# A convolution, attention and expert kernel: the last chunk's normalization, the gate's maximum, the expert weight buffers and the final loads of the closing stage are rearranged

## The diff under test

1. **Last chunk.** For the last chunk of the last image the reload (`ln`) is dropped. `g1` transposes straight from the slot of `XR` in which `FAd` made the sum, and waits for that sum (`s_y2`).
2. **Gate maximum by chunks.** A new DVE step `g5c` takes the maximum over 512 columns behind each `g4`, for all four images; `g5` takes the maximum of these eight numbers.
3. **Ten weight buffers.** `WG[7]` is now `E2N` ("e_and_minus_max"), `WG[8]` is half of `E1` ("e_twice") and half of `XP` ("normed_tokens_second_and_probs"), `WG[9]` is `VT`. They are filled behind `g10`, behind the store of `p` and the transposes `g11`, and behind `g12`. Groups 10 to 15 are refills.
4. **Final inputs.** `YF` and `PF` stand in other buffers; the counts are 7, 9, 10 and 12 groups, and the loads for images 2 and 3 are issued only when the expert outputs have been stored (`s_eo`).

```diff
@@ plan: gate(b)
-            residual_load(("g1", b, ch))
-            statistics("g1", b, ch, [("SP", "ln", "g1", b, ch)] + idle, ring)
+            if (b, ch) == (BATCH - 1, NCH - 1):
+                source = ("DVE", "FAd", b, 1, PER - 1)
+            else:
+                residual_load(("g1", b, ch))
+                source = ("SP", "ln", "g1", b, ch)
+            statistics("g1", b, ch, [source] + idle, ring)
...
-        put("DVE", "g5", (b,), 4.5, [("DVE", "g4", b, NCH - 1)], 5)
+            put("DVE", "g5c", (b, ch), 0.7, [("DVE", "g4", b, ch)], 5)
+        put("DVE", "g5", (b,), 0.4, [("DVE", "g5c", b, ch) for ch in range(NCH)], 5)
@@ plan: weights
-    for i in range(8):
+    for i in range(10):
...
-            behind = late + ([("SP", "ln", "g1", BATCH - 1, NCH - 1)] if i > 2 else [])
+            behind = late + ([("SP", "ln", "g1", BATCH - 1, NCH - 2)] if i > 2 else [])
...
+        elif i == 7:
+            behind = [("DVE", "g10", BATCH - 1)]
+        elif i == 8:
+            behind = [("SP", "g10", BATCH - 1), ("PE", "g11", BATCH - 1, 3)]
@@ buffers
-        WG += [(F[:, SUP:TOK], xta(1)), (AD[:, 0, :], AD[:, 1, :]), (vt[:, 0:SUP], vt[:, SUP:TOK])]
+        WG += [(F[:, SUP:TOK], xta(1)), (AD[:, 0, :], AD[:, 1, :]), (E2N[:, 0:SUP], E2N[:, SUP:TOK])]
+        WG += [(E1[:, SUP:TOK], XP[:, 0:SUP]), (vt[:, 0:SUP], vt[:, SUP:TOK])]
...
-        YF = [(XP[:, 0:SUP], XP[:, SUP:TOK]), (E2N[:, 0:SUP], E2N[:, SUP:TOK]), WG[0], WG[2]]
-        PF = [E1[:, SUP:TOK], WG[1][0], WG[1][1], WG[3][0]]
+        YF = [WG[6], WG[7], WG[9], WG[0]]
+        PF = [XP[:, SUP:TOK], WG[8][0], WG[8][1], WG[1][0]]
@@ SP
                 if i == 7:
+                    sp.wait_ge(s_sp, BATCH)
+                if i == 8:
+                    sp.wait_ge(s_ww, at["ww", ("g11", BATCH - 1, 3)])
+                    sp.wait_ge(s_p, 16 * BATCH)
+                if i == 9:
                     sp.wait_ge(s_pl, BATCH)
...
-            sp.wait_ge(s_p, BATCH * 16)
-            for b, free in enumerate((8, 10, 10, 12)):
+            for b, free in enumerate((7, 9, 10, 12)):
                 sp.wait_ge(s_wu, free)
+                if b == 2:
+                    sp.wait_ge(s_eo, 64)
@@ PE g1
-                ln_loaded(pe, ("g1", b, ch))
-                v = XR[:, ln_slot(("g1", b, ch)), :]
+                if (b, ch) == (BATCH - 1, NCH - 1):
+                    pe.wait_ge(s_y2, NCH * BATCH)
+                    v = XR[:, (NCH * BATCH - 1) % 2, :]
+                else:
+                    ln_loaded(pe, ("g1", b, ch))
+                    v = XR[:, ln_slot(("g1", b, ch)), :]
@@ DVE
+            def g5c(b, ch):
+                dve.wait_ge(s_wf, at["wf", ("g4", b, ch)])
+                v.tensor_reduce(GM[:, ch:ch + 1], LOG[:, CHUNK * ch:CHUNK * ch + CHUNK], AXX, ALU.max).then_inc(s_gm, 1)
             def g5(b):
-                dve.wait_ge(s_wf, at["wf", ("g4", b, NCH - 1)])
-                link(v.tensor_reduce(SM[0:EXP, 8:9], LOG, AXX, ALU.max))
+                dve.wait_ge(s_gm, NCH * b + NCH)
+                link(v.tensor_reduce(SM[0:EXP, 8:9], GM[:, :], AXX, ALU.max))
```

More of the change, by code:

```diff
@@ L507, in hybrid_kernel @@
         TOP = sb("top_values", [EXP, 8])
+        GM = sb("gate_chunk_max", [EXP, NCH])
         PL = sb("pooled", [128, EXP, BATCH])
@@ L600, in hybrid_kernel @@
         s_y2 = sem("context_residual_added")
+        s_gm = sem("gate_chunk_max_ready")
         s_lx = sem("gate_max_ready")
@@ L1393, in _ @@
                   "FAd": FAd, "L1": L1, "L2": L2, "L3": L3, "L4": L4, "L5": L5, "G1": G1, "G2": G2, "G3": G3, "G4": G4,
-                  "Ea": Ea, "Ev": Ev, "S": S_, "M": M, "M1": M1_, "g1": g1, "g2": g2, "g3": g3, "g4": g4, "g5": g5,
+                  "Ea": Ea, "Ev": Ev, "S": S_, "M": M, "M1": M1_, "g1": g1, "g2": g2, "g3": g3, "g4": g4, "g5": g5, "g5c": g5c,
                   "g7": g7, "g8": g8, "g9": g9, "g10": g10, "g11": g11, "g12": g12})
```

## What the kernel has to compute

```python
x = x + conv_attention(group_norm(x))                    # layer 0, kept as y1
t = to_tokens(x)                                         # [4, 4096, 128]
t = t + causal_tanh_attention(layer_norm(t))             # layer 1, kept as y2
# layer 2: every expert picks the 8 tokens that it weighs most
probs = softmax(layer_norm(t) @ gate_w.T + gate_b, axis=tokens)      # [4, 4096, 64]
topv, topi = top_k(probs over tokens, 8)
pooled = sum_k topv * layer_norm(t)[topi]                # [4, 64, 128]
h = gelu(pooled @ weight1[e] + bias1[e])                 # 512 wide, per expert
eo = h @ weight2[e] + bias2[e]                           # [4, 64, 128]
t = t + scatter_add(topi, topv * eo)
```

## The kernel as it stood

| | us |
|---|---|
| median of 3 runs | 6069.92 (6067.6 to 6073.39) |
| the profiled execution | 6069.7 |
| span of its trace | 6067.9 |
| PE busy | 5298.9 |
| ACT busy | 4961.1 |
| DVE busy | 2138.8 |
| POOL busy | 2008.1 |
| moved by DMA | 116.13 MB |

### Its profile

The page is one execution under the profiler, slowest core; times in us unless marked ns, Lnnn a source line. Parts: engine busy times, 40 slices in busy tenths (PEclk is TensorE's granted clock), DMA queues, the critical chain, the costliest instruction groups (busy, mean ns, idle before and its releaser), DMA issues. The chain is left out here.

```text
span 6067.9 us, 73597 instructions
## 1 busy us (share of the span) xinstructions
PE 5298.9 (87%) x29588; PEld 1737.0 (29%) x29588; DVE 2138.8 (35%) x3588; ACT 4961.1 (82%) x4234; POOL 2008.1 (33%) x1644
## 2 busy tenths in 40 slices
PE   6999988999999987999999987899999987666646
PEld 2233332223333332222333332222333332111112
DVE  8621236531131247551321246552232244000132
ACT  0128959999989969999969969999968959999950
POOL 0265441124454431114454441113455441111100
PEclk8999999999999998999999998999999999888977
DMA  0000000000000010000000010000000010000028
GB/s 25 1 14 8 11 28 1 1 1 4 8 18 7 9 42 8 1 1 1 12 14 8 11 42 8 1 1 1 8 18 8 11 38 15 0 1 1 11 102 266
DMA packets 35907, 116.13 MB, mean 19 GB/s; under 512 B 5040, under 2 KB 5872, under 8 KB 28464
## 3 DMA queue, kind: packets, MB, share of 16 engines
q1 hardware_dynamic: 34752, 111.04, 5.6%
q10 hardware_dynamic: 816, 0.39, 0.0%
HBM read 81.73 MB, written 29.49 MB: 18 GB/s over the span
## 5 line engine op out<-in xcount | busy, mean ns | idle before, releaser
L859 ACT ACTIVATE tanh_slots<-query_part,key_part 128x2048 f32<-128x2048 f32 (+41 forms) x3072 | 4175.4, 1473 | 179.5 <-DVE key_part L1270 110.0
L927 PE MATMUL ps<-tanh_slots,packed 128*32 128x512 f32 (+2 forms) x18432 | 2083.8, 589 | 432.7 <-ACT tanh_slots L859 422.9
L812 POOL TENSOR_TENSOR context_and_exp_sums<-context_and_exp_sums,exp_scores 128x512 f32<-128x512 f32 (+3 forms) x544 | 635.5, 1188 | 1960.1 <-ACT exp_scores L871 1594.5
L927 PEld LDWEIGHTS ps<-tanh_slots,packed 128*32 128x32 f32 x18432 | 541.7, 113 | 1804.2 <-ACT tanh_slots L859 934.2
L880 ACT ACTIVATE _tokens_second_and_probs<-ps 128x1024 f32<-128x1024 f32 x512 | 541.9, 1058 | 602.8 <-PE ps L955 416.7
L825 POOL TENSOR_TENSOR conv_prob_sums<-conv_prob_sums,_tokens_second_and_probs 128x512 f32<-128x512 f32 x480 | 616.4, 1284 | 1190.6 <-ACT _tokens_second_and_probs L880 1182.7
L965 PE MATMUL ps<-_tokens_second_and_probs,asm_tokens 128*128 128x512 f32 x2048 | 1000.5, 614 | 1.8 <-DVE tmp_low L1188 1.8
L1332 DVE TENSOR_REDUCE row_max_parts<-ps 128x1 f32<-128x512 f32 x1024 | 623.7, 679 | 308.4 <-PE ps L1043 308.4
L1182 DVE TENSOR_TENSOR context_and_exp_sums<-context_and_exp_sums,ps 128x512 f32<-128x512 f32 (+3 forms) x544 | 346.1, 639 | 878.4 <-PE ps L938 877.4
L827 POOL TENSOR_TENSOR conv_prob_sums<-conv_prob_sums,_tokens_second_and_probs 128x512 f32<-128x512 f32 x480 | 617.6, 1287 | 37.6
L1166 DVE TENSOR_TENSOR exp_scores<-exp_scores,packed 128x128 f32<-128x128 f32 x128 | 76.4, 597 | 1522.1 <-ACT exp_scores L871 1522.1
(11 more groups left out here) (158 smaller groups left out, 2491.1 us busy)
## 6 DMA issues: line engine op xcount, KB each, us to landing
y_scratch<-residual_chunks SPq DMA_DIRECT2D x64, 256.0 KB, 2.0
residual_chunks<-y_scratch SPq DMA_DIRECT2D x64, 256.0 KB, 2.8
tanh_slots<-in_wg SPq DMA_DIRECT2D x16, 1024.0 KB, 9.9
residual_chunks<-in_x SPq DMA_DIRECT2D x32, 256.0 KB, 2.7
query_part<-in_x SPq DMA_DIRECT2D x4, 1024.0 KB, 5.1
normed_tokens_first<-in_x SPq DMA_DIRECT2D x4, 1024.0 KB, 7.2
p_scratch<-e_twice SPq DMA_DIRECT2D x4, 1024.0 KB, 6.7
query_part<-in_wg SPq DMA_DIRECT2D x4, 1024.0 KB, 8.3
```

The lines of the kernel that those rows point to most:

```text
L812: pool.tensor_tensor(dst, dst, src, ALU.add).then_inc(s_ds, 1)
L859: nc.scalar.activation(S[:, 4 * (R % 2) + k, q:SUP], F[:, SUP * blk.s + q:SUP * blk.s + SUP], ACT.Tanh, bias=keypart(blk.b, kg, kg + 1)).t ...
L927: last = mm(PS[32 * k:32 * k + 32, t, off:CHUNK], w2k[:, g, :], S[:, 4 * (R % 2) + k, CHUNK * t + off:CHUNK * t + CHUNK], start=(g == 0), ...
```

## On the chip

Run time went down by 0.73%.

| | before | after |
|---|---|---|
| median of the runs beside it, us | 6068.76 (4 runs, 6065.38 to 6073.39) | 6027.73 (4 runs, 6020.11 to 6029.39) |
| the profiled execution, us | 6069.7 | 6020.11 |
| span of its trace, us | 6067.9 | 6018.3 |

The ratio is 0.9927, with a 95% interval of 0.9915 to 0.9938: 41 us by the medians, where 31 were forecast, and the time lies under the range (6031 to 6047). The profiled execution of after is the fastest of its four; its span is 49.6 us shorter, and some of that is the execution's own, as the experiments show.

The account below looks back on a forecast made before the run. ACT's tanh rows set the pace up to 5850 us, then two holes of 25.4 and 42.1 us without computing. Gains of 14.8 + 3.5 + 12.5 = 30.8 us off 6069.7 gave 6038.9, stated as 6039, range 6031 to 6047.

Parts of the forecast that it names:

- Last chunk: Between the last sum and PE's transposes: store, wait and reload fall out of the path, 14.8 us gained.
- Maximum: In the last gate: one 512-wide reduction and one of 8 numbers replace the 4096-wide one, 3.5 us gained.
- I take 0: In the gates of images 0 to 2: the shorter maximum and new order give nothing; range -2 to +4.
- the bound of +2 us: In the gates of images 0 to 2: the most that could be gained there, 2 us.
- Ten buffers: In the experts: PE never waited for weights before, six refills arrive in time, so nothing is lost or gained.
- Final inputs: From the experts' end to the kernel's end: splitting the loads around the outputs' store gains 12.5 us, between 10 and 17.
- L: Landing of the expert outputs' store, forecast at T + 10.5, between T + 6 and T + 13.
- T: The end of the experts, where the store of their outputs is issued; forecast 68.9 us after the experts' start.
- 2 x 14.8 = 29.6 us: Behind the store: loading the final inputs of images 2 and 3 takes 14.8 us an image.
- Rival A: Loads behind the store run at the refills' 419 GB/s, not 210: end at T + 51.7, 6027 us; chance 6%.
- Rival B: The load of the expert outputs starves beside 6.3 MB of loads: T + 69 to T + 74, 6044.5 to 6049.5; 14%.
- Rivals C and D: C: ACT stands in three gates, 36 us lost, 6075, 2%. D: the final inputs' change gains nothing, 6051.6, 3%.

Follow-up runs that it names:

- part 1 alone: The kernel before with only the last chunk normalized where it was added, without the reload: 6058.12 us against 6071.55, ratio 0.9979.
- order_only: The kernel before with the planner's new order for the maximum by chunks but the old reduction instructions: 6068.68 us (12 runs), ratio 0.9991.

## Afterwards

### Why the prediction was wrong

- **Last chunk: right.** 14.8 us forecast, 14.8 found, and the store that now lands 19.1 us after its issue holds up only the expert constants, which are there long before 5894. What was missing is the clock: I kept PE's durations up to the gate and did not ask what the shorter wait of PE does behind it. The experts begin at the lower level and rise later, 71.1 us in place of 68.9. Shown by part 1 alone: 13.4 us net by the medians.
- **Maximum: right at the end**, 3.55 us. **"I take 0" for the gates of images 0 to 2 failed**, and so did the bound of +2 us. With the maximum by chunks alone the medians differ by 12.2 us (at least 9 by the interval), 3.4 of them at the end. The rows that I had weighed, DVE's order against one idle stretch of DVE, said rightly that nothing is lost; that a new order can also gain I did not price. PE's clock went with the gain, but is not shown to be its cause. The whole 10.2 us of the two traces can't be put down to it: executions of one program differ by 5.7 us in that stage.
- **Ten buffers: right in that PE never waits**, and worth more than forecast (13.9 of the 23.3 us, without any split).
- **Final inputs: the mechanism was right, two sizes were off.** It was the queue that bound the end behind the store, as said: the last sum is at 6009.8, and the DMA engines are full until about 6016.5. L was T + 7.4, not T + 10.5, since image 1's loads were all but done (the rate is down to 118 GB/s from T + 1.7 to T + 4.7; they had been put until T + 7.7) and the store met a nearly empty queue. The step that failed is "2 x 14.8 = 29.6 us" for images 2 and 3: it took the rate of a full mixed queue for that of a fresh start. The last p landed 25.5 us behind L where 31.5 was forecast, and the outputs went at 419, not 404 GB/s. From L to the end 45.6 us in place of 53.3. Rival A said "210 against 419 GB/s is unexplained" and then "only the kind of load can be its reason, and that stays". The kind of load was the reason, but it did not stay: the loads to 64 partitions bring all down to 210 in a full queue, while behind a fresh start the rate alternates. A's time (6027, T + 51.7) is nearer to the measured one (6027.73, T + 53.0) than the forecast, and partly by luck: its 15 us for images 2 and 3 did not come, and an earlier L made up for it. A load that is unexplained should have widened the range, and 6% was too little for "something between".
- **Rival B** (the load of the outputs starves) did not come: PE had the outputs at L + 14.7, where L + 20.5 was worked out from all 512 pieces going one for one with those of the loads. By the queues' counts in steps of 2 us, 288 packets went in the third step (L + 4 to L + 6) beside 66 of the loads, and only the rest went one for one (61 to 63, 84 to 82, 80 to 81). Rivals C and D were wrong.
- Summed: the forecast's 30.8 us, + 10.8 at the end, - 2.2 in the experts, + 0.05, + 10.2 in the attention of those two executions, is 49.6 but for the rounding. By the medians the forecast missed by 10.2 us (41.0 against 30.8), and there the closing stage is most of it: 10.8 - 2.2 = 8.6. The attention's part in the miss is 2 us on this chip and 11 on the next (48.7 - 37.7).

### What to carry to other kernels

A small transfer on which everything waits should not stand beside a full queue: either the large ones wait for it or, better, they are made fast enough to be gone. Look at how many partitions a load fills before taking its rate as given, since a load to 64 partitions slows its neighbours in the queue as well; here two DMAs of 0.5 MB made into one of 1 MB turned 14.8 us an image into about 7.5 and made the split needless. And an edit of a planner's table far from the bound has an effect of its own that no local sum shows: compare the length of each stage in several traces before believing a few us.

### What the runs showed of the hardware that was not expected

- Final loads (1 MB to 128 partitions and 0.5 MB to 64, in turn) run at 206 to 217 GB/s in a full queue; behind a fresh start the rate alternates between about 390 and 235; with all of them to 128 partitions they run at 406 to 419.
- The load of the outputs (512 pieces of 512 bytes) takes 3.5 us from its first issue to PE in an empty queue, 14.7 beside the narrow loads and 16.2 beside the wide ones, though these are faster.
- The same span of work takes 1378.9, 1382.3 or 1385.8 us, and PE is at the lower clock level for 54 to 55, 58 or 68 to 69 us of it.
- PE's clock rises 9 us behind the start of the experts where PE waited 20.5 us for the reload before, and 13 to 14 us behind it where that wait is gone; the experts take 68.9 and 71.1 us.
- Two executions of one program can differ by 41 us (`order_only`, 6043.34 to 6084.17); the 23 runs of the kernel before beside them lie between 6053.63 and 6079.07.
